# Four attention and feed-forward layers: a new order of TensorE's products, a normalisation moved to ScalarE, and a bias made a product

### Which function is being tuned?

```python
def _L0_xattn_ref(queries, keys, values, masks, Wq, bq, Wk, bk, Wv, bv, Wo, bo):
    ...
    scores = jnp.where(masks[:, None, :, :], scores, jnp.float32(-1000000000.0))
    attn = jax.nn.softmax(scores, axis=-1)
    out = jnp.einsum('bhqk,bhkd->bhqd', attn, v)
    cat = out.transpose(0, 2, 1, 3).reshape(B, S, VALUE_DIM)
    cat = cat.transpose(0, 2, 1).reshape(B, S, VALUE_DIM)
    return cat @ Wo + bo
...
x = x + _L0_xattn_ref(_layernorm(x, axis=-1), ctx_1024, ctx_1024, mask_BxSxS2_bf1, ...)
x = x + _L0_ffn_ref(_layernorm(x, axis=-1), ...)      # 8 experts, one for each token
x = x + _L1_xattn_ref(_layernorm(x, axis=-1), ctx_1024, ...)  # linear, no softmax
x = x + _L1_ffn_ref(_layernorm(x, axis=-1), ...)
x = x + _L2_xattn_ref(_layernorm(x, axis=-1), ctx_1024, ...)  # bias by relative position, no bo
x = x + _L2_ffn_ref(_layernorm(x, axis=-1), ...)
x = x + _L3_xattn_ref(_layernorm(x, axis=-1), ctx_1024, ctx_1024, fside_Bx16xSxS2_0, ...)
x = x + _L3_ffn_ref(_layernorm(x, axis=-1), ...)      # 8 experts, two for each token, and a shared one
```

### What does the change do?

On TensorE the second product of the odd tile (`apply_probs(odd)`) and the output product of the even tile now stand ahead of the values of the next chunk, and the output product of the odd tile stands ahead of the next scores. In the first and the third attention the output bias is a product of the identity with the bias rows, summed in the same PSUM region as the output product, and POOL's sum on `x` is gone. In the first two attentions ACT normalises the rows with a scale and a bias (POOL works out the bias, minus mean times scale); in the third DVE still does it, at the end of the turn before and not behind the reading of the scores. The statistics run one chunk further ahead.

```diff
@@ -143,7 +143,7 @@
         lnA = sb("lnA", [P, CH])
         stA = sb("stA", [P, 2, 2, 6])
         mvA = sb("mvA", [P, 2, 2, 2])
-        rsA = sb("rsA", [P, 2, 2, 2])
+        rsA = sb("rsA", [P, 2, 2, 3])
         qT = [sb(f"qT{n}", [P, CH]) for n in range(2)]
         kT = sb("kT", [P, CH])
         k_heads = [sb(f"k_heads{n}", [P, 4, CH]) for n in range(2)]
...
@@ -735,15 +734,21 @@
                 out_at = tail_bank[i % 2][:, 0:P]
                 if a == 0:
                     pe.wait_ge(a_cat, i + 1)
-                    for h2 in range(2):
-                        r = mm(out_at, cat[i % 2][:, h2, :], wo0[:, h2, :], start=(h2 == 0), stop=(h2 == 1))
                 else:
                     pe.wait_ge(a_ct, i - 15)
-                    r = mm(out_at, catT[i % 2][:, :], wo2[:, :] if a == 1 else w3T[:, 3, :], start=True, stop=True)
+                if a != 1:
+                    mm(out_at, ident[:, :], bias_out[:, a // 2, :], start=True, stop=False)
+                if a == 0:
+                    for h2 in range(2):
+                        r = mm(out_at, cat[i % 2][:, h2, :], wo0[:, h2, :], start=False, stop=(h2 == 1))
+                else:
+                    r = mm(out_at, catT[i % 2][:, :], wo2[:, :] if a == 1 else w3T[:, 3, :], start=(a == 1), stop=True)
                 r.then_inc(a_out, 1)
 
             def attention(a):
                 first = 8 * a
+                if a != 1:
+                    pe.wait_ge(setup_ev, job_done("bias0" if a == 0 else "bias3"))
                 if a == 0:
 
                     ln_transposes(0)
...
@@ -764,8 +769,6 @@
                         transposes(odd)
                     if c < 6:
                         project(a, cg + 2)
-                    if c < 7:
-                        values(a, cg + 1)
                     if c:
                         if a:
                             cat_transpose(even)
...
@@ -773,8 +776,12 @@
                             pe.wait_ge(ctx_summed, 2)
                         apply_probs(odd)
                         project_out(a, even)
+                    if c < 7:
+                        values(a, cg + 1)
+                    if c:
                         if a:
                             cat_transpose(odd)
+                        project_out(a, odd)
                     if c < 7:
                         scores(cg + 1)
                     if a == 0 and c == 0:
...
@@ -782,8 +789,6 @@
                         for t in range(TILES):
                             r = mm(psC[:, 2 * t:2 * t + 2], tok_in[:, t * P:(t + 1) * P], dup_mask[:, 0:2 * DH:DH], start=True, stop=True)
                         r.then_inc(ctx_summed, 1)
-                    if c:
-                        project_out(a, odd)
                     transposes(2 * cg)
                 even, odd = 16 * a + 14, 16 * a + 15
                 transposes(odd)
...
@@ -1024,6 +1029,15 @@
                     yield NAMES[n]
 
             list(copy_jobs(0, FIRST))
+
+            def normalise_rows(c, cg):
+
+                ac.wait_ge(a_rstd, 3 * cg + 3)
+                ac.wait_ge(a_lnp, cg)
+                for t in range(2):
+                    last = act(xnA[:, t, :], x[:, c * CH + t * D:c * CH + (t + 1) * D], ACT.Identity,
+                               bias=rsA[:, cg % 2, t, 2:3], scale=rsA[:, cg % 2, t, 1:2])
+                last.then_inc(a_xn, 1)
 
             def ln_copy(cg):
                 ac.wait_ge(a_lnp, cg + 1)
...
@@ -1092,8 +1106,12 @@
                     ac.wait_ge(pad_added, 4)
                 qk_copy(a, first)
                 v_copy(first)
+                if a != 2:
+                    normalise_rows(1, first + 1)
                 ln_copy(first + 1)
                 qk_copy(a, first + 1)
+                if a != 2:
+                    normalise_rows(2, first + 2)
                 for c in range(8):
                     cg = first + c
                     even, odd = 2 * cg - 2, 2 * cg - 1
...
@@ -1106,15 +1124,18 @@
                         p_copy(odd)
                     if c < 6:
                         qk_copy(a, cg + 2)
+                    if c and a:
+                        cat_copy(even)
                     if c < 7:
                         v_copy(cg + 1)
                     if c and a:
-                        cat_copy(even)
                         cat_copy(odd)
                     if a == 0 and c == 0:
                         ac.wait_ge(ctx_summed, 1)
                         act(ctx_sum[:, :], psC[:, 0:B], ACT.Copy).then_inc(ctx_summed, 1)
                     exponent(a, 2 * cg)
+                    if c < 5 and a != 2:
+                        normalise_rows(c + 3, cg + 3)
                 even, odd = 16 * a + 14, 16 * a + 15
                 p_copy(even)
                 exponent(a, odd)
...
@@ -1285,17 +1306,12 @@
                     pool.wait_ge(a_xn, cg - 1)
                 rs = rsA[:, cg % 2]
                 nc.gpsimd.tensor_scalar(rs[:, :, 0], mvA[:, cg % 2, :, 1], EPS, 1.0, ALU.add, ALU.mult).then_inc(a_rstd, 1)
-                pool.wait_ge(a_rstd, 2 * cg + 1)
+                pool.wait_ge(a_rstd, 3 * cg + 1)
                 nc.gpsimd.tensor_tensor(rs[:, :, 1], rs[:, :, 0], minus_half[:, 0:2], ALU.pow).then_inc(a_rstd, 1)
-
-            def normalise_rows(c, cg):
-
-                pool.wait_ge(a_rstd, 2 * cg + 2)
-                pool.wait_ge(a_lnp, cg)
+                pool.wait_ge(a_rstd, 3 * cg + 2)
                 for t in range(2):
-                    last = nc.gpsimd.tensor_scalar(xnA[:, t, :], x[:, c * CH + t * D:c * CH + (t + 1) * D],
-                                                   mvA[:, cg % 2, t, 0:1], rsA[:, cg % 2, t, 1:2], ALU.subtract, ALU.mult)
-                last.then_inc(a_xn, 1)
+                    last = nc.gpsimd.tensor_scalar(rs[:, t, 2:3], mvA[:, cg % 2, t, 0:1], rs[:, t, 1:2], -1.0, ALU.mult, ALU.mult)
+                last.then_inc(a_rstd, 1)
 
             def subtract(i):
                 m = i % 4
...
@@ -1319,12 +1335,6 @@
                 pool.wait_ge(a_side[m], 32 * (ii // 4 + 1))
                 nc.gpsimd.tensor_tensor(side[m], side[m], add3[:, ii * S:(ii + 1) * S].unsqueeze(1).broadcast_to([P, H, S]),
                                         ALU.add).then_inc(a_sidef, 1)
-
-            def add_bias(c, a):
-
-                pool.wait_ge(a_xn, 8 * a + c + 1)
-                xs = x[:, c * CH:(c + 1) * CH].rearrange("p (t d) -> p t d", t=2)
-                nc.gpsimd.tensor_tensor(xs, xs, bias_out[:, a // 2, :].unsqueeze(1).broadcast_to([P, 2, D]), ALU.add).then_inc(a_xb, 1)
 
             def attention(a):
                 first = 8 * a
...
@@ -1336,23 +1346,16 @@
                 else:
                     key_heads(first)
                 rows_rstd(first + 1)
-                if a != 2:
-                    normalise_rows(1, first + 1)
-                if a == 0:
-                    pool.wait_ge(setup_ev, job_done("bias0"))
+                rows_rstd(first + 2)
                 for c in range(8):
                     cg = first + c
-                    if c < 6:
-                        rows_rstd(cg + 2)
-                        if a != 2:
-                            normalise_rows(c + 2, cg + 2)
+                    if c < 5:
+                        rows_rstd(cg + 3)
                     if c < 7:
                         if a == 2:
                             side_sum(2 * c + 2)
                         else:
                             key_heads(cg + 1)
-                    if a != 1:
-                        add_bias(c, a)
                     subtract(2 * cg)
                     if c < 7 and a == 2:
                         side_sum(2 * c + 3)
...
@@ -1520,7 +1523,7 @@
 
             def normalise_rows(c, cg):
 
-                v.wait_ge(a_rstd, 2 * cg + 2)
+                v.wait_ge(a_rstd, 3 * cg + 3)
                 if cg:
                     v.wait_ge(a_lnp, cg)
                 for t in range(2):
...
@@ -1581,8 +1584,6 @@
 
             def residual(a, i):
                 v.wait_ge(a_out, i + 1)
-                if a != 1:
-                    v.wait_ge(a_xb, i // 2 + (1 if a == 0 else -7))
                 ii = i % 16
                 xs = x[:, ii * D:(ii + 1) * D]
                 tt(xs, xs, tail_bank[i % 2][:, 0:P], ALU.add).then_inc(a_x, 1)
...
@@ -1601,12 +1602,13 @@
                     normalise_rows(0, 0)
                 if a == 1:
                     v.wait_ge(rel_in, 32)
-                wait_x(1)
-                a_stats(1, 8 * a + 1)
-                wait_x(2)
+                for c in range(1, 3):
+                    wait_x(c)
+                    a_stats(c, 8 * a + c)
                 if a == 2:
                     normalise_rows(1, 8 * a + 1)
-                a_stats(2, 8 * a + 2)
+                wait_x(3)
+                a_stats(3, 8 * a + 3)
                 if a == 0:
                     ternary_in()
 
...
@@ -1618,20 +1620,22 @@
                     cg = 8 * a + c
                     even, odd = 2 * cg - 2, 2 * cg - 1
```

(13 more changed lines are left out.)

### What does the profiler show before the change?

The page is one execution under the profiler, slowest core; times in us unless marked ns, Lnnn a source line. Parts: engine busy times, 40 slices in busy tenths (PEclk is TensorE's granted clock), DMA queues, the critical chain, the costliest instruction groups (busy, mean ns, idle before and its releaser), DMA issues.

```text
span 752.0 us, 14835 instructions
## 1 busy us (share of the span) xinstructions
PE 557.5 (74%) x5041; PEld 418.1 (56%) x5041; DVE 373.3 (50%) x1118; ACT 295.3 (39%) x621; POOL 365.6 (49%) x389
## 2 busy tenths in 40 slices
PE   3688887548997389777877977778775339998980
PEld 2477776415775347566665655556555217855550
DVE  2627887730443676466563354565658202333333
ACT  2226663113332033265553436666522104444440
POOL 0648964550344332678733256877533760034551
PEclk9559997555999589799985996888955658999995
DMA  6550000046120950000000004647001111112226
GB/s 172 134 171 3 2 2 4 22 94 111 48 53 19 219 93 1 1 2 3 2 1 2 1 1 75 94 62 108 3 2 47 60 50 37 37 38 68 68 57 167
DMA packets 86382, 40.06 MB, mean 53 GB/s; under 512 B 48560, under 2 KB 82543, under 8 KB 86310
## 3 DMA queue, kind: packets, MB, share of 16 engines
q1 hardware_dynamic: 77478, 30.66, 19.4%
q0 software_dynamic: 3584, 6.36, 2.6%
q10 hardware_dynamic: 5248, 2.11, 1.9%
HBM read 28.99 MB, written 10.11 MB: 52 GB/s over the span
## 4 chain that ended last, share of the span: by engine, by line
PE 60%; issue 10%; DVE 10%; ACT 8%; another core or an unknown queue 3%; POOL 3%; DMA 2%; SPq 2%; ACTq 0%; POOLq 0%; DVEq 0%
PE psC L931 9%; PE psT L356 6%; PE psS L908 5%; PE psL L356 4%; PE psC L726 3%; PE psO L726 3%; PE psQ L702 3%; PE psS L685 3%; ACT pT L1076 3%; PE psS L822 3%; PE psO L356 3%; PE psT L838 2%; PE psQ L674 2%; PE psQ L675 2%
## 5 line engine op out<-in xcount | busy, mean ns | idle before, releaser
L1398 POOL DMA_INDIRECT results<-work x64 | 62.1, 970 | 137.1 <-DVE work L1847 122.1
L1303 POOL TENSOR_TENSOR work<-work,mx 128x1024 f32<-128x1024 f32 x48 | 90.6, 1902 | 67.8 <-DVE mx L1560 67.8
L931 PE MATMUL psC<-expert_w,hT 128*128 (+2 forms) x480 | 72.9, 289 | 22.3 <-DVE work L1847 9.5
L931 PEld LDWEIGHTS psC<-expert_w,hT 88*128 88x128 f32 (+1 forms) x480 | 61.4, 196 | 30.0 <-issue 27.3
L1076 ACT ACTIVATE pT<-psT 128x512 f32<-128x512 f32 x96 | 53.3, 595 | 42.1 <-PE psT L356 40.9
L356 PE MATMUL psT<-first_tab,work 128*128 128x128 f32 x384 | 60.8, 311 | 8.4 <-ACT work L1069 8.2
L1398 POOL DMA_INDIRECT dispatched<-pay,slot x48 | 47.8, 996 | 30.2 <-DVE slot L1793 16.5
L356 PEld LDWEIGHTS psT<-first_tab,work 128*128 128x128 f32 x384 | 51.1, 162 | 12.1 <-ACT work L1069 11.6
L908 PE MATMUL psS<-expert_w,xnF 128*128 x128 | 57.2, 529 | 0.0
L1560 DVE TENSOR_REDUCE mx<-work 128x16 f32<-128x1024 f32 x48 | 56.1, 1211 | 0.3
L1069 ACT ACTIVATE work<-work 128x1024 f32<-128x1024 f32 x48 | 50.6, 1054 | 3.3 <-POOL work L1303 3.2
(11 more groups left out here) (304 smaller groups left out, 1269.5 us busy)
## 6 DMA issues: line engine op xcount, KB each, us to landing
pay<-in_fside_Bx16xSxS SPq DMA_DIRECT2D x32, 256.0 KB, 5.5
work<-dispatched SPq DMA_DIRECT2D x64, 65.0 KB
pay<-results SPq DMA_DIRECT2D x12, 256.0 KB, 4.7
expert_w<-in_L_ffn_W SPq DMA_DIRECT2D x1, 2048.0 KB, 8.8
expert_w<-in_L_ffn_W SPq DMA_DIRECT2D x8, 256.0 KB, 6.8
dispatched<-pad_row SPq DMA_DIRECT2D x17, 65.0 KB, 1.8
tok_in<-batch_scratch ACTq DMA_DIRECT2D x2, 512.0 KB, 7.9
results<-work POOLq DMA_INDIRECT x64
```

Source lines behind the costliest of these rows:

```text
L931: r = mm(psC[:, 0:D], hbT[q % 2][0:kk, f * P:(f + 1) * P], w, start=(f == 0), stop=(f == chunks - 1))
L1303: nc.gpsimd.tensor_tensor(sc[m], sc[m], mx[m][:, :].unsqueeze(2).broadcast_to([P, H, S]), ALU.subtract).then_inc(a_sub, 1)
L1398: nc.gpsimd.indirect_dma_start(dst, bass.IndirectOffsetOnAxis(ap=places, axis=0), src, None, bounds_check=limit, oob_is_err=False).then_in ...
```

### What were the times without the change?

| what | before |
|---|---|
| median of 3 runs | 752.48 us (747.96 to 754.5) |
| the profiled execution | 753.86 us, span 752.0 us |
| PE (TensorE matmul) busy | 557.5 us, 74% |
| DVE / ACT / POOL busy | 373.3 / 295.3 / 365.6 us |
| instructions | 14835 |
| mean granted clock of TensorE | 0.805 of full speed |
| chain of waits, by engine | PE 60%, issue 10%, DVE 10%, ACT 8%, POOL 3% |

### What did the forecast say?

It took the chain of waits through TensorE's products and ACT's copies as the bound. Second attention about 1 us less, first 0 to 1 us more, third within 4 us either way: 1 to 2 us less, 751 us, range 744 to 758.

### Faster or slower?

The kernel now needs 2.4% more time.

The changed kernel took 771.42 us in the median of 10 runs (765.48 to 778.86), the kernel before 752.78 us in the median of 10. The ratio is 1.0236 with a 95% interval from 1.0195 to 1.0278: slower by 2.4%. Runs over 1.5% above the fastest of the same kernel are left out of the ratios, and where an experiment's runs lie far apart all their times are given.

A forecast was written before the change was run, and what follows sets the result against it.

The forecast's parts named there:

- the wait at roughly 1.3 us a turn: Third attention: even tile's output waits for a copy behind four key copies, values behind it; roughly 1.3 us lost per turn.
- between 4 us better and 4 us worse: Third attention as a whole: normalisation gain against copy wait and bias products, ending 4 us better to 4 us worse.
- The gain that was forecast there: Third attention: DVE's normalisation leaves the chain, 1 to 1.6 us in some three of seven turns, 3 to 5 us or more.
- 0 to 1 us more in all: First attention: the bias products eat what the new order gives, so 0 to 1 us more in all.
- 0.2 to 0.3 us a tile: First attention: the bias adds one product to two that take 0.64 us, about 0.2 to 0.3 us for each tile.
- A tenth of a microsecond less per turn: Second attention: 0.1 us less in each turn, about 1 us with a faster first normalisation.
- Relieving POOL pays little: All three attentions: POOL, busy 35.23 of 38.36 us in the first, is hardly on the chain; relieving it alone pays little.
- The rival: Third attention: the wait behind the key copies costs 1.3 us every turn, clock at 0.86 or below; about 758 us, no separate chance.

### Why was the prediction wrong?

The prediction was 751 us, in a range from 744 to 758; the kernel took 771.4. It named the place of the main loss and priced it by the length of the wait alone, it did not see the loss at the start, and it put the first attention too low.

**The main cause: in the third attention the even tile's output product stands ahead of the values on TensorE and waits for an ACT copy that stands behind four copies of the keys.** With that one copy moved ahead of the query and key copies and nothing else altered, the kernel took 752.0 us instead of 771.4. The traces place 13.4 us of this in the third attention, where the middle turns went from 13.69 to 10.83 us; the other 6 us are not placed. The prediction put the wait at roughly 1.3 us a turn, and the trace has 1.41. It failed in what follows from the wait. Behind it the granted clock fell from 1.00 to a mean of 0.70 over the next 5.7 us, and the values' products took 1.98 us where they take 1.09 at full clock. Over six turns the same products kept TensorE busy 63.53 us with the wait and 55.60 us without it, so the clock cost 7.9 us and the standing still 5.5 us. The Trainium skill, in "TensorE: Matmul & The Clock Gate", section "HAM oscillation — how this bites in real kernels", tells of a loop in which each round's wait lowers the clock for the round behind it. The trace agrees for four equal turns of 13.68 to 13.70 us in a row, with the clock at 0.73 and 0.70 behind the wait in two of them. It does not for every such wait: the kernel before waits 1.27 us for the same copy in each of six turns, and in three of them, of 10.62, 10.62 and 9.54 us, the clock was 1.00 throughout.

**Seen from the kernel before, the third attention lost only 5.0 us,** 92.02 us against 86.98, where the prediction had set "between 4 us better and 4 us worse". The wait of 1.3 us was not new in length: the kernel before had one of 1.27 us for the same copy. The prediction itself had TensorE standing still before the change while ACT copies, and did not set this off against the new wait. What TensorE newly waits for is the odd tile's copy, 5.0 us in six turns, which the prediction left out. The bias products, which it named there without a number, cost 0.4 to 0.5 us a turn (an estimate: TensorE is busy 9.08 us in a turn at full clock with them, and 8.55 and 8.70 us in two without). With the new order alone put into the kernel before, one trace has 93.56 us for the seven turns, and three of four runs lay above all 13 runs of the kernel before.

**The gain that was forecast there was real, and hidden.** DVE's normalisation leaving the chain was to give 3 to 5 us or more. Before, TensorE waited up to 1.5 us for it in some turns, and the turns with such waits were 13.57 to 16.52 us long beside others of 10.62. With this normalisation in its new place in the third attention, but the old order and no bias products, the seven turns took 82.46 us in the one trace, 4.5 us less than before. With the whole change and the copy moved they took 78.63 us, 8.3 us less. In the changed kernel the mean clock over six turns was 0.87, against 0.86 before: the clock was to stop falling behind the one wait, and it fell behind the other.

**The step that was missing: the start.** The prediction did not look at what stands ahead of DVE's first reading of scores. The change puts the statistics of chunk 3 there, and they wait 7.08 us for ACT's first normalisation to free a buffer, with 6 us of preparation and then the reading behind them. The first product with probabilities comes 5.2 us later. With these statistics behind the first turn's maxima it came at 52.10 us instead of 56.89. With the copy moved as well, the ratio to the kernel before fell from 0.9994 to 0.993, 4.8 us, give or take some 4. The Trainium skill, in "PSUM — Partial Sum Buffer", section "Engine vs sequencer instructions", says that the queues of ScalarE, VectorE and GpSimd are strictly first in, first out. The trace agrees: DVE began the preparation, which waits for nothing of ACT's, at 27.46 us, right behind the statistics.

**The first attention: mis-sized.** "0 to 1 us more in all" was 3.7 us more. The bias product was put at 0.2 to 0.3 us a tile. With the bias back on POOL the middle turns went from 10.06 to 9.84 us, so it costs 0.11 us a tile there. The larger part is the order, which was taken to pay for the bias: with the bias on POOL and the late statistics the seven turns still take 72.31 us, against 69.15 before. This holds the new order and ACT's normalisation together, and they were not taken apart. But the sixth turn, which has no projections and no normalisation, shows the order's share. Values used to lie there between the transposed probabilities and the odd tile's product. Now TensorE waits for ACT's copy:

```profile
110.46 1.09 PE L355 MATMUL psT<-first_tab,work 128*128 128x128 f32 x8
112.35 1.11 PE L725 MATMUL psC<-vals,pT 128*64 128x18 f32 x32 [0.80 <-ACT pT L1090]
```

That turn takes 9.84 us (9.61 without bias products) and took 8.55.

**The second attention: too small to tell as a sum.** A tenth of a microsecond less per turn was forecast, and about 1 us in all. The turns at full clock are 10.38 us against 10.62. The seven together gave 0.6 us, less than the 2.3 us by which two traces of the old code differ, since the turns in which the clock falls vary: the first turn alone was 13.71 us here, 10.62 before, and between 10.38 and 17.15 in the experiments. Ahead of this attention 1.7 us were lost, and why is not settled.

**Relieving POOL pays little:** this was not tested by itself. POOL lost 22.1 us of busy time, and with its bias sum put back the turns of the first attention became 0.22 us shorter, not longer.

**The rival** in the prediction was this same wait, costing its 1.3 us each turn "and keeps the clock at 0.86 or below", at 758 us. For the third attention it came close: the clock there was 0.87, and the attention 5.0 us longer. The 13 us that it still lacked lie mostly outside that attention: in the layout of the two traces the start has 5.2 us, the first attention 3.7, the way to the second 1.7, and the unchanged last stretch 2.5. What neither it nor the forecast said is what the clock held back: with the wait gone it was 0.97. Whether the kernel before would gain from the same move of the copy was not tried, so the 752.0 us of the changed kernel with the copy moved does not say what the order itself is worth.

### What carries over to other kernels?

When a product is moved ahead in TensorE's order, look at where the copy that feeds it stands in the other engine's program, and move that with it; here one copy in the wrong place was worth 19 us. A wait that comes back in every turn can cost slow products behind it besides its own length, so size it by rows at both clocks; whether the clock falls was not told by the length of the wait alone here. And work that is pulled one step further ahead also comes ahead of the first step of the loop: check what it waits for at the start.

### What did the runs show of the hardware?

Behind a single wait of 1.41 us the granted clock was at a mean of 0.70 over the next 5.7 us, in one turn after another; more than half of the 13.4 us that the moved copy gave back in the third attention was that clock. A wait of 1.27 us in a turn of 10.62 us, and one of 1.40 us in a turn of 11.85 us, left it at 1.00. In the first attention, with a wait of 0.80 us a turn, it stayed at 1.00 over the 40 us of four turns.

Less work on TensorE did not mean less time. With the bias products of the changed kernel taken off it, one run had turns of 17.04 us at a clock of 0.60 in the third attention, where the changed kernel had 13.69 at 0.88, and three of four runs took 788 to 790 us. Such slow turns repeat: in a run of 780.4 us the second attention had three of 17.15 us in a row at a clock of 0.50, beside others of 10.38.
